# The last of six spline cubes moved from VectorE to GpSimd

**Trace summary.** One profiled execution on the slowest core, in us unless ns is written; L12 is line 12 of the kernel. 1 busy time (PEld: TensorE's weight loads), 2 busy tenths in 40 slices (PEclk: granted clock), 3 DMA queues, 4 the chain that ended last, 5 costly groups with the idle time before them and its releaser, 6 DMA issues. The chain is left out here.

```text
span 3659.7 us, 31935 instructions
## 1 busy us (share of the span) xinstructions
PE 1467.6 (40%) x6906; PEld 1063.0 (29%) x6906; DVE 2478.9 (68%) x7109; ACT 1040.4 (28%) x1913; POOL 2571.6 (70%) x2382
## 2 busy tenths in 40 slices
PE   0154002666000045555500000029964767775763
PEld 0033002554000044554500000016642434443653
DVE  6677887553876767777688266637647999995542
ACT  0000333221000044444411000014425777774000
POOL 6672775777788777777577767767737777770676
PEclk9998556887555566666755555555556888887555
DMA  8392442111777532333166022224435454440232
GB/s 349 108 385 56 109 103 63 40 38 39 265 272 268 189 100 87 98 98 101 51 216 223 1 79 86 81 76 151 149 98 113 104 118 107 106 119 22 90 95 72
DMA packets 182687, 450.49 MB, mean 123 GB/s; under 512 B 54336, under 2 KB 84549, under 8 KB 182578
## 3 DMA queue, kind: packets, MB, share of 16 engines
q1 hardware_dynamic: 90568, 247.27, 19.8%
q0 software_dynamic: 75264, 124.63, 14.4%
q10 hardware_dynamic: 16746, 77.48, 5.4%
HBM read 221.05 MB, written 232.72 MB: 124 GB/s over the span
## 5 line engine op out<-in xcount | busy, mean ns | idle before, releaser
L794 POOL DMA_INDIRECT out_x<-f_row,tail_idx x392 | 416.6, 1063 | 244.7 <-issue 118.7
L786 POOL DMA_INDIRECT dense_xd<-in_x,dst_idx x196 | 264.8, 1351 | 76.6 <-issue 59.8
L794 POOL DMA_INDIRECT h_table<-t_d,tail_idx x196 | 226.0, 1153 | 92.0 <-issue 57.5
L1428 PE MATMUL at_turned<-ident,at_h 128*128 128x128 f32 x392 | 95.4, 419 | 465.1 <-ACT at_h L1394 412.7
L934 POOL DMA_INDIRECT node_dst<-node_table,dst_idx x196 | 213.2, 1088 | 94.6 <-issue 62.3
L927 POOL DMA_INDIRECT node_table<-node_src,tail_idx x196 | 233.9, 1193 | 59.7 <-issue 59.7
L2086 PE MATMUL kan_val<-kan_cube,w_kan 128*128 128x512 f32 (+1 forms) x672 | 274.7, 567 | 0.0
L786 POOL DMA_INDIRECT kan_ys<-out_x,src_idx x196 | 228.9, 1168 | 59.8 <-issue 59.1
L786 POOL DMA_INDIRECT l_got<-wide_rows,edge_no x196 | 185.1, 944 | 115.3 <-issue 59.1
L1897 POOL DMA_INDIRECT kan_hd<-d_rows,node_dst x196 | 222.2, 1134 | 60.0 <-issue 60.0
L786 POOL DMA_INDIRECT l_yd<-out_x,dst_idx x196 | 193.1, 985 | 69.3 <-issue 59.4
(11 more groups left out here) (384 smaller groups left out, 5531.6 us busy)
## 6 DMA issues: line engine op xcount, KB each, us to landing
bulk_rows<-in_x SPq DMA_DIRECT2D x55, 896.0 KB, 5.7
out_x<-bulk_rows ACTq DMA_DIRECT2D x55, 896.0 KB, 4.7
h_table<-more_zeros SPq DMA_DIRECT2D x36, 704.0 KB
h_table<-table_zeros SPq DMA_DIRECT2D x35, 704.0 KB
x_src<-l_got SPq DMA_DIRECT2D x28, 448.0 KB, 3.1
x_dst<-dense_xd ACTq DMA_DIRECT2D x28, 448.0 KB, 2.6
at_xs<-x_src SPq DMA_DIRECT2D x28, 448.0 KB, 3.8
at_xd<-x_dst SPq DMA_DIRECT2D x28, 448.0 KB
```

The lines of the kernel that those rows point to most:

```text
L786: pool.indirect_dma_start(out[:, k, :], None, table, bass.IndirectOffsetOnAxis(ap=idx[:, t:t + 1], axis=0)).then_inc(sem, 16)
L794: pool.indirect_dma_start(table, bass.IndirectOffsetOnAxis(ap=idx[:, t:t + 1], axis=0), rows[:, k, :], None, bounds_check=N - 1, oob_is_er ...
L1428: ins = nc.tensor.transpose(turned_rows[:, k * D:(k + 1) * D], h[:, side * G + k, :], m.ident[:, :])
```

**Old kernel.**

| quantity | value |
|---|---|
| median time | 3660.3 us |
| the profiled execution: its time, its span | 3661.37 us, 3659.7 us |
| VectorE (DVE) busy, 2860 to 3260 us of the span | 90.6 to 91.2 us in each 100 |
| GpSimd (POOL) busy, the same stretch | 79.3 to 79.4 us in each 100 |
| ScalarE (ACT) busy, the same stretch | 77.0 to 79.7 us in each 100 |
| TensorE (PE) busy, the same stretch | 70.6 to 77.1 us in each 100 |
| first gather of the spline stage, last matmul of its cubes | 2721.6 us, 3347.1 us |

**Computes.**

```python
def _kan(x, base_weight, spline_weight):
    N, Fin = x.shape
    Fout = base_weight.shape[0]
    grid = _make_grid(Fin, x.dtype)
    bases = _b_splines(x, grid)          # cubic, 8 bases per feature
    base_out = jax.nn.silu(x) @ base_weight.T
    spline_out = bases.reshape(N, -1) @ spline_weight.reshape(Fout, -1).T
    return base_out + spline_out
...
HW_KAN = _kan(h, base_weight, spline_weight)
...
out = jax.ops.segment_sum(att[:, None] * HW_KAN[col], row, num_segments=N)
```

**Change tried.** The multiplication of the sixth cube leaves VectorE's list. GpSimd does it, with a semaphore of its own, for group g-3 after it has issued the gathers of group g; the last three groups' cubes follow the last gathers. GpSimd's loop over pairs is written as a loop over groups with the same gathers and waits. TensorE waits for the new semaphore ahead of the last of the seven products, and ScalarE ahead of its first two distances of the next group.

```diff
+            def fetch(g):
+                i, slot = divmod(g, 2)
+                if g >= 2:
+                    pool.wait_ge(s_x3, g - 1)
...
+            def last_cube(g):
+                pool.wait_ge(s_square, (g + 1) * KNOTS)
+                n = KNOTS - 1
+                nc.gpsimd.tensor_tensor(cube[n][:, :], cube[n][:, :], near_act[n % 2][:, :], ALU.mult).then_inc(s_last_cube, 1)
+
+            for g in range(3):
+                fetch(g)
+            for g in range(3, NG):
+                fetch(g)
+                last_cube(g - 3)
+            for g in range(NG - 3, NG):
+                last_cube(g)
...
-                for n in range(KNOTS):
+                for n in range(KNOTS - 1):
                     dve.wait_ge(s_square, g * KNOTS + (n + 1))
                     source = near_dve[n] if n < DVE_KNOTS else near_act[n % 2]
                     v.tensor_tensor(cube[n][:, :], cube[n][:, :], source[:, :], ALU.mult).then_inc(s_cube, 1)
...
                     elif not first:
-                        act.wait_ge(s_cube, g * KNOTS)
+                        act.wait_ge(s_cube, g * (KNOTS - 1))
+                        act.wait_ge(s_last_cube, g)
...
-                    if n:
-                        pe.wait_ge(s_cube, g * KNOTS + n)
+                    if n == KNOTS:
+                        pe.wait_ge(s_last_cube, g + 1)
+                    elif n:
+                        pe.wait_ge(s_cube, g * (KNOTS - 1) + n)
```

More of the change, by code:

```diff
@@ L1877, in kan @@
         s_yd = [sem(f"yd_in{i}") for i in (0, 1)]
-        s_near_dve = sem("near_dve_made")
+        s_near_dve, s_last_cube = sem("near_dve_made"), sem("last_cubed")
         s_ys = [m.lasting_sem(f"kan_ys_in{i}") for i in (0, 1)]
@@ L1888, in _ @@
                 nc.gpsimd.memset(knots[:, n:n + 1], knot[n]).then_inc(s_made, 1)
[L1890 to L1903, removed]
+            def fetch(g):
+                i, slot = divmod(g, 2)
+                if g >= 2:
+                    pool.wait_ge(s_x3, g - 1)
+                for k in range(G):
+                    t = g * G + k
+                    pool.indirect_dma_start(hd[slot][:, k, :], None, m.d2_rows,
+                                            bass.IndirectOffsetOnAxis(ap=places[:, t, 1:2], axis=0)).then_inc(s_hd[slot], 16)
+                if g >= 2:
+                    pool.wait_ge(s_hs, g - 1)
+                    pool.wait_ge(s_x3_out[slot], i * 16)
+                gather(pool, ys[slot], out, m.src_idx[o], g, s_ys[slot])
+            def last_cube(g):
[9 more added lines that the diff above has]
+                last_cube(g)
         @block.sync
@@ L2017, in near @@
                     if a >= 2:
-                        act.wait_ge(s_cube, g * KNOTS + (n - 1))
+                        act.wait_ge(s_cube, g * (KNOTS - 1) + (n - 1))
                     elif not first:
-                        act.wait_ge(s_cube, g * KNOTS)
+                        act.wait_ge(s_cube, g * (KNOTS - 1))
+                        act.wait_ge(s_last_cube, g)
                     nc.scalar.activation(near_act[n % 2][:, :], ht[slot][:, :], ACT.Relu, bias=knots[:, n:n + 1], scale=-1.0).then_inc(s_near, 1)
```

**After the run.** The kernel now needs 0.69% more time.

The kernel became slower: 3687.35 us (median of 4 runs, 3686.29 to 3688.17) against 3661.75 us for the kernel before beside it; the ratio is 1.0069, 95% interval 1.0055 to 1.0084. The profiled execution took 3686.29 us, its span is 3684.6 us.

A forecast was written before the change was run, and what follows sets the result against it. GpSimd was taken to bound the spline stage: 20.7 + 2.0 - 0.5 = 22.2 us a group, +36 us over about 24 groups, less 4 to 8 us at the end, giving 3690 us, 8 times in 10 between 3662 and 3716.

The forecast's parts named there:

- GpSimd was full: Spline stage: GpSimd's 392 gathers wait for next to nothing but their own issue, 20.70 us a group.
- GpSimd needs about 2.0 us for the multiplication: Spline stage: GpSimd's added 128x896 multiplication, estimated at 2.0 us; writing 896 values alone takes 0.8 us.
- this stretching: Spline-stage gathers stretched to about 1.6 us, mostly beside VectorE's two-input operations; may fall by 0.4 to 0.5 us a group.
- 22.2 us a group: GpSimd's group in the spline stage: 20.7 + 2.0 - 0.5 us, with VectorE waiting for its gathers.
- the lag of three groups costs nothing: Spline stage: the square GpSimd's multiplication needs is there at about the time the gathers end; no cost.
- the end of the stage gives back 4 to 8 us: End of the spline stage: VectorE has no gathers to wait for, giving back some 4 to 8 us.
- 29.7 us in its sum: Spline stage's net loss: +36 us over about 24 groups, less some 4 to 8 us at the end.
- The prediction's way to a faster kernel: Spline stage: GpSimd multiplies in about 1 us, stretching about 1.3 us, group 19.7 us; faster by over 0.2% had chance 0.15.
- The 18.5 us a group: Spline stage: VectorE, without one 1.09 us multiplication and most of a 1.09 us wait, could go at about 18.5 us.

**Why the prediction was right.**

The main cause: GpSimd had no free time in the spline stage, and the multiplication of 2.09 us (2.24 us with the gap to the next gather) was put into its queue, so that VectorE, which lost a multiplication, came to wait 2.8 us a group for GpSimd's gathers. With only 1 of the 896 columns multiplied on GpSimd, everything else as in the change, the kernel took 3650.22 us; with all of them 3687.35 us; with two such multiplications 3738.51 us. Each full multiplication costs the kernel 37 and then 51 us. With GpSimd's loop written out group by group and all six multiplications left on VectorE it took 3660.66 us, against 3661.07 us for the kernel before beside it: the new form of the loop costs nothing.

That GpSimd was full was read from its waits, not from its busy share. Its busy share was 79%, below VectorE's 91%. But each gather is followed by 0.3 us of issue that no other engine ends, and 0.94 to 1.77 us of gather plus that issue, fourteen times, made up the whole 20.70 us of a group. This step held: after the change GpSimd again waits for nothing but its issue in the 24 groups that count, and the group is longer by what was added to it, less what the gathers got shorter.

That GpSimd needs about 2.0 us for the multiplication was an estimate, bounded from below by a fill; it measured 2.09 us against 1.09 us on VectorE. The Trainium skill states this on the page "GPSIMD Engine Reference", section "4.1 Engine selection": about 2 times slower than VectorE for operations with two inputs. The traces here agree, 2.09 / 1.09 = 1.9. The gaps about it were not counted, but they make up for it: some 0.2 us about the multiplication stand in the place of 0.30 us of issue between two gathers, so that it adds 1.97 us to the group.

A gather is stretched when it meets a two-input operation of VectorE; the prediction let this stretching fall by 0.4 to 0.5 us a group, because VectorE has one such operation less of eight. This held: the gathers' time beyond 0.94 us each fell from 3.25 to 2.71 us a group, by 0.54 us. The long gather that is gone is the one that started 0.28 us into VectorE's sixth multiplication in nearly every group of the kernel before. When VectorE was given an operation of the same shape back (3705.45 us), GpSimd lost 3.28 us a group again: 2.38 us on its gathers, and 0.90 us on its own multiplication, which VectorE's now held. With 2.0 us and 0.5 us the forecast was 20.7 + 1.5 = 22.2 us a group; with 1.97 us and 0.54 us it came to 1.4 us more than before (20.68 us), 22.10 us. That the mean came so close is in part luck of the phase. In 18 of the 24 groups a gather starts within 0.1 us of VectorE's first addition and isn't held; in the other six it starts 0.06 to 0.13 us into that addition, takes 1.76 to 1.85 us, and the group is 0.9 us longer.

That the lag of three groups costs nothing held: GpSimd waited for squares only in the last three groups, 43.0 us, while the stage was emptying. (With one column multiplied, when GpSimd came round sooner, it waited in six groups more, 7.9 us.) That the end of the stage gives back 4 to 8 us was too much: it gave 2.1 us. With one column multiplied it gave 3.3 us, so the multiplication's time explains a part of this; the rest is not shown. That left 31.8 us in the stage of the profiled execution, where the prediction had 29.7 us in its sum. The timed 25.6 us are less: in the profiled executions the other stages were 6.9 us shorter, mostly a scatter of the first layer, which the prediction had no means to see and whose cause stays open.

The prediction's way to a faster kernel, of 3635 us, failed on the multiplication's time, since it needed about 1 us, and on the stretching, which it put at 1.3 us a group where 2.7 us were left. The 18.5 us a group that VectorE could do by itself were never reached even with one column on GpSimd (20.0 to 21.0 us a group), since the gathers by themselves, stretched as they are beside VectorE, need about 20 us.

**What to carry to other kernels.**

Before work is moved to an engine with a lower busy share, look at what its idle gaps end by: GpSimd at 79% with every gap called issue was as full as VectorE at 91%. What a move costs is the time on the engine that receives it, at its own price (here 2.09 us for 1.09 us saved); what it saves counts only as far as that engine lets the other run ahead. And where two engines hinder each other, a shift of 0.1 us in where their operations meet can change what one of them loses, here by 0.9 us a group.

**What the runs showed of the hardware.**

An indirect gather of GpSimd that starts while VectorE is inside a two-input operation of 128x896 is held until about the end of that operation, and one that starts just ahead of it is not. In the kernel before, from 2800 to 3260 us, the 88 gathers that started with 0.8 to 1.0 us of such an operation still to run took 1.62 to 1.78 us, the 22 that started with 0.1 to 0.2 us of it left took 1.0 us, and the 22 that started at most 0.15 us ahead of one took 0.94 to 0.96 us. In the kernel in which GpSimd multiplies one column of the 896, VectorE's addition starts at 3049.75 us and a gather at 3049.88, which takes 1.77 us:

```profile
3049.75 1.08 DVE L1947 TENSOR_TENSOR kan_yd<-kan_yd,kan_hd 128x896 f32<-128x896 f32 x1
```

In the changed kernel, the gather starts at 3049.45 us, the same addition at 3049.51, and the gather takes 0.94 us:

```profile
3049.45 0.94 POOL L786 DMA_INDIRECT kan_ys<-out_x,src_idx  x1 [0.30 <-issue]
3049.51 1.09 DVE L1947 TENSOR_TENSOR kan_yd<-kan_yd,kan_hd 128x896 f32<-128x896 f32 x1
```

Between a multiplication of GpSimd and an operation of VectorE with two inputs the later one waits likewise: VectorE's second addition, 1.08 us undisturbed, took 1.53 us in the changed kernel, where it was issued during GpSimd's multiplication. GpSimd's multiplication took 2.99 us where VectorE had been given a sixth multiplication again and started it 0.05 us ahead. The Trainium skill, page "SBUF — State Buffer", section "Who interferes with whom", says that a VectorE instruction with two SBUF inputs contends with a GpSimd instruction that reads SBUF, and that the order of issue decides who is blocked. The traces agree, in both directions, with one exception: where GpSimd multiplied twice in a row, VectorE's addition, issued during the first multiplication, was passed by the second, which started 0.54 us after it, and took 3.58 us.
